# Eight expert tiles a loop turn on TensorE, with sixteen expert numbers loaded at once

## What was changed

TensorE's loop holds eight tiles a turn in both stages. Each turn begins with one load of sixteen numbers, two neighbouring groups of eight as they already lie in SBUF. Eight tiles instead of four stand ahead of the loop, so that it has 11 turns in place of 23 in the small stage and 2 in place of 5 in the large one. Buffers, semaphores and the other engines are as before.

```diff
-                def turn(j, u, e_gu, e_d, first=True, second=True, third=True, fourth=True):
+                def turn(j, u, e_gu, e_d, first=True, second=True, third=True, fourth=True, loads=None):
                     if first:
-                        pe.wait_ge(*S("loaded", 16 * (j // 4 + 1) if isinstance(j, int) else j4_loads, u))
+                        pe.wait_ge(*S("loaded", 16 * (j // 4 + 1) if isinstance(j, int) else loads, u))
...
-                ev, ed = experts(0, 0, 4), experts(row_d, 0, 4)
-                for j in range(4):
-                    turn(j, j, ev[j - 1] if j else None, ed[j - 3] if j == 3 else None,
+                ev, ed = experts(0, 0, 8), experts(row_d, 0, 8)
+                for j in range(8):
+                    turn(j, j % 4, ev[j - 1] if j else None, ed[j - 3] if j >= 3 else None,
                          second=j >= 1, third=j >= 2, fourth=j >= 3)
-                with pe.Fori(1, moe.tiles // 4) as q:
-                    j = q * 4
+                with pe.Fori(1, moe.tiles // 8) as q:
+                    j = q * 8
                     _, e = nc.values_load_multi_w_load_instructions(
-                        turn_experts[0:1].rearrange("p q u -> p (q u)")[:, bass.ds(q * 8, 8)], engines=PEe, min_val=0,
+                        turn_experts[0:1].rearrange("p q u -> p (q u)")[:, bass.ds(q * 16, 16)], engines=PEe, min_val=0,
                         max_val=moe.experts - 1, skip_runtime_bounds_check_because="routing clamps them")
-                    ev = e[0:4]
-                    ed = [nc.s_assert_within(v, 0, (moe.experts - 1) >> row_d, skip_runtime_bounds_check_because=
-                                             "they are halves of those experts") for v in e[4:8]]
-                    j4_loads = j * 4 + 16
-                    for u in range(4):
-                        turn(j + u, u, ev[u], ed[u])
+                    for u in range(8):
+                        at = u // 4 * 8 + u % 4
+                        turn(j + u, u % 4, e[at], nc.s_assert_within(
+                            e[at + 4], 0, (moe.experts - 1) >> row_d,
+                            skip_runtime_bounds_check_because="they are halves of those experts"), loads=j * 4 + 16 * (u // 4 + 1))
```

## The program it belongs to

```python
# layer 0 (N = 1024 tokens, E = 64, F = 64, K = 4)
g = silu(einsum('nd,edf->nef', flat, wg)); u = einsum('nd,edf->nef', flat, wu)
routed = einsum('ne,nef,efd->nd', comb, g * u, wd)
# layer 1 (T = 1024 tokens, E = 8, M = 512, K = 2)
for e in range(E):
    h = silu(x @ w0[e]) * (x @ w1[e])
    out = out + cw[:, e:e + 1] * (h @ wo[e])
```

## Baseline

| what | us |
|---|---|
| median of 3 runs | 1091.81 (1087.30 to 1095.37) |
| the profiled execution, own time | 1090.62 |
| its span | 1088.6 |
| TensorE matmul busy in the span | 793.0 (73%) |
| VectorE busy | 590.3 (54%) |
| ScalarE busy | 467.7 (43%) |
| GpSimd busy | 220.0 (20%) |
| granted TensorE clock, mean | 0.852 of full speed |

### Profiler output for the unedited kernel

The page is one execution under the profiler, slowest core; times in us unless marked ns, Lnnn a source line. Parts: engine busy times, 40 slices in busy tenths (PEclk is TensorE's granted clock), DMA queues, the critical chain, the costliest instruction groups (busy, mean ns, idle before and its releaser), DMA issues.

```text
span 1088.6 us, 17282 instructions
## 1 busy us (share of the span) xinstructions
PE 793.0 (73%) x4739; PEld 544.5 (50%) x4741; DVE 590.3 (54%) x2112; ACT 467.7 (43%) x1246; POOL 220.0 (20%) x232
## 2 busy tenths in 40 slices
PE   5897677767667888870788874779776634999970
PEld 3665445446555767760555643444443322666640
DVE  4557433545614665656667868667569430323327
ACT  1888443334113444430488770767576421111100
POOL 1210011000473666565000000000000033111122
PEclk9999799767797999995799996695898756999995
DMA  9950190000125555546000001900000002111003
GB/s 299 325 177 2 39 423 2 0 1 1 49 103 166 164 169 165 165 136 221 1 1 2 2 1 60 405 1 0 0 0 1 1 31 85 40 48 46 32 32 112
DMA packets 57860, 95.40 MB, mean 88 GB/s; under 512 B 6993, under 2 KB 49361, under 8 KB 56273
## 3 DMA queue, kind: packets, MB, share of 16 engines
q1 hardware_dynamic: 49200, 71.65, 20.1%
q0 software_dynamic: 8064, 22.08, 5.7%
q10 hardware_dynamic: 544, 1.05, 0.3%
HBM read 55.78 MB, written 38.97 MB: 87 GB/s over the span
## 4 chain that ended last, share of the span: by engine, by line
PE 54%; DVE 16%; ACT 12%; issue 10%; POOL 4%; DMA 3%; SPq 0%; DVEq 0%; ACTq 0%
PE psum L795 12%; PE psum L811 9%; PE psum L508 5%; POOL sorted_x L2199 4%; ACT expert_in L1393 3%; PE psum L1006 3%; PE psum L921 3%; PE psum L785 3%; PE psum L500 3%; PE psum L802 2%; PE psum L933 2%; PE psum L577 2%; PE psum L897 1%; PE psum L492 1%; PE psum L522 1%
## 5 line engine op out<-in xcount | busy, mean ns | idle before, releaser
L2207 POOL DMA_INDIRECT y_rows<-work x120 | 114.9, 958 | 197.7 <-DVE work L1818 182.4
L795 PE MATMUL psum<-expert_in,work 128*128 x576 | 148.8, 389 | 1.1 <-issue 1.1
L1794 DVE CAST work<-work 128x1 f32 (+1 forms) x120 | 18.5, 154 | 188.3 <-ACT work L1298 187.1
L811 PE MATMUL psum<-expert_out,work 128*128 x384 | 108.2, 395 | 1.2 <-DVE work L1818 0.7
L795 PEld LDWEIGHTS psum<-expert_in,work 128*128 128x128 f32 x576 | 87.1, 195 | 37.2 <-issue 36.5
L1290 ACT ACTIVATE work<-work 128x2 f32<-128x2 f32 x120 | 24.4, 203 | 165.3 <-PE psum L785 157.1
L785 PE MATMUL psum<-const,work 128*128 128x128 f32 x240 | 49.0, 287 | 54.4 <-DMA work<-sorted_x 38.2
L2142 POOL TENSOR_TENSOR work<-work,w_region 128x512 f32<-128x512 f32 x8 | 10.1, 1263 | 344.7 <-DVE y_acc L1567 205.4
L1468 ACT ACTIVATE work<-psum,work 128x256 f32<-128x256 f32 x128 | 70.9, 561 | 8.2 <-DVE work L2012 7.6
L811 PEld LDWEIGHTS psum<-expert_out,work 128*128 128x128 f32 x384 | 63.7, 191 | 13.1 <-issue 6.4
L785 PEld LDWEIGHTS psum<-const,work 128*128 128x128 f32 x240 | 32.5, 145 | 74.4 <-DMA work<-sorted_x 39.7
(11 more groups left out here) (247 smaller groups left out, 1628.9 us busy)
## 6 DMA issues: line engine op xcount, KB each, us to landing
expert_in<-in_expert_in SPq DMA_DIRECT2D x8, 2048.0 KB, 14.7
sorted_x<-expert_out SPq DMA_DIRECT2D x15, 1032.0 KB, 13.6
work<-sorted_x SPq DMA_DIRECT2D x120, 129.0 KB
expert_out<-in_expert_out SPq DMA_DIRECT2D x4, 2048.0 KB, 28.0
work<-y_rows SPq DMA_DIRECT2D x4, 1024.0 KB, 9.6
work<-y_rows SPq DMA_DIRECT2D x4, 512.0 KB, 5.4
y_rows<-work POOLq DMA_INDIRECT x120, 2.4
out<-x_res SPq DMA_DIRECT2D x2, 512.0 KB, 2.9
```

Source lines behind the costliest of these rows:

```text
L795: last = mm(dst, xgT[a][:, kc, :], w, start=kc == 0, stop=kc == 1)
L811: last = mm(bank[moe.y_banks[a]][:, 0:DIM], hidT[a][:, n * 128:(n + 1) * 128], w_d[:, bass.ds(e_d, 1), n, :], start=n == 0, stop=n == n_k - 1)
L2207: P.indirect_dma_start(out=y_rows[moe.stage], out_offset=bass.IndirectOffsetOnAxis(ap=y_to[:, j:j + 1], axis=0), in_=y_tile[j % 4], in_off ...
```

## On the chip

Run time went down by 0.73%.

| | before | after |
|---|---|---|
| median of 20 runs, us | 1090.80 (1087.30 to 1095.97) | 1088.22 (1074.29 to 1093.55) |
| mean of the 20, us | 1091.5 | 1085.6 |
| profiled execution, own time / span, us | 1090.62 / 1088.6 | 1089.37 / 1087.4 |
| TensorE busy, us | 793.0 | 793.9 |
| granted clock, mean of the span | 0.852 | 0.850 |

The ratio is 0.9927, 95% interval [0.9901, 0.9954], about 8 us less.

A forecast was written before the change was run, and what follows sets the result against it. TensorE was taken to bound the small stage, waiting at turn boundaries only for its own instructions. Boundaries falling from 23.0 to 19.8 us gave about 3 us off 1091.8, so 1088.5 us, range 1080 to 1099.

The forecast's parts named there:

- 3 were forecast: Small stage: 23 x 1.0 = 23.0 us before, 11 x 1.8 = 19.8 us after, a gain of about 3 us.
- The small stage is bound by TensorE, and its boundaries wait only for its own sequencer: Small stage: TensorE sets the pace and waits 0.81 us at the turn boundary shown, only for its own instructions.
- GpSimd and VectorE idle at the same boundaries: Small stage's boundaries: both engines idle there too, so neither takes the gain of about 3 us away.
- A boundary costs 1.0 us with eight numbers: Small stage before: about 0.8 us of waiting plus 0.2 us of slower first transposes at each turn boundary.
- A boundary costs 1.8 us with sixteen numbers: Small stage after: a load of sixteen takes about 1.5 us, making each of 11 boundaries 1.8 us.
- 0.1 us a number: Register load: estimated cost per number, from 742 ns for eight against about 346 ns for one to four.
- The load alone makes the gap: Small stage's boundary: the load of eight numbers, 742 ns in the median, is nearly the whole 0.81 us gap.
- The large stage gains nothing: Large stage: TensorE runs without a gap, as 1.89 us of queued down matmuls cover the load; no gain.
- Fetching instructions anew for a body twice as long, 1121 us: Loop's jump back: 13 turns each wait some 2.5 us, adding 32 us; chance of over 1% slower 0.15.

The follow-up runs named there:

- second comparison: The changed kernel run again, unaltered, beside the kernel before on the same chip: ratio 0.9960 [0.9912, 1.0008], means 1083.0 and 1091.0 us.

## Afterwards

### Why the prediction was right in its sign and range, and where a term was off

**Main cause.** The kernel became 0.7% faster (0.9927 [0.9901, 0.9954]; 5.9 us by the means of twenty executions each), and the part that the traces tie to the loop is 5.2 us in the small expert stage, 156.95 to 151.78 us. At a turn's boundary TensorE's sequencer does three things one after the other: it closes the loop and computes the address (0.48 us until the load starts), loads the expert numbers (0.75 us for eight, 1.33 us for sixteen), and starts the next transposes (0.16 us). Only what is longer than the 0.67 us of matmuls already handed over is seen as a gap. Halving the boundaries halves the loop's part and the fixed part of the loads; the part per number stays.

**That the kernel's time came out within 0.3 us of the forecast (1088.2 for 1088.5 us) is luck.** The stage gave 5.2 us where 3 were forecast, the program's start lost 1.9 us that nobody had forecast, and the part between the stages moves by more than either from one trace to the next.

**The small stage is bound by TensorE, and its boundaries wait only for its own sequencer: right.** With the load taken out of the loop, so that every turn multiplies with the first turn's experts and the amount of work stays the same, the stage fell from 156.95 to 136.4 us with four tiles a turn, and from 151.78 to 135.4 us with eight (one execution each). No other engine took the time over. That GpSimd and VectorE idle at the same boundaries isn't so at the gap shown, from 388.67 to 389.48 us: VectorE works until 389.37 and GpSimd until 389.40. But they had room, as these two kernels show.

**A boundary costs 1.0 us with eight numbers: right.** The load costs (156.95 - 136.4) / 23 = 0.89 us a turn, and the branch alone 0.08 us (the difference of 1.0 us between the two kernels without loads, over 12 branches). The middle of the stage, from the transposes of tile 16 to those of tile 88, gives the same: there eight tiles took 12.66 us before, with two boundaries, and 10.72 us with no load and one branch of 0.07 us, so a boundary cost (12.66 - 10.72 + 0.07) / 2 = 1.0 us. Some 0.73 us of it are the gap, the rest lies in the first matmuls behind it, which follow one another more slowly (0.43 us for 0.22).

**A boundary costs 1.8 us with sixteen numbers: too much; this is the term that was mis-sized.** The forecast took 0.1 us a number, from 742 ns for eight against the median of 346 ns of a mixed lot of loads of one, three and four numbers. That lot doesn't follow the count: in the kernel before, one number took 0.31 us, four took 0.33 to 0.53 us, and three took 0.92 to 0.99 us. Loads of eight and sixteen give (1332 - 742) / 8 = 74 ns, and doubling the numbers with four tiles a turn cost 65 ns a number in the stage. The boundary after the change costs (151.78 - 135.4) / 11 + 0.08 = 1.57 us. With the measured terms the sum is 23 x 0.97 - 11 x 1.57 = 5.0 us in place of 3; as these terms come from the same stage times, that the sum meets the 5.2 us is no check of them. The middle of the stage is one: eight tiles took 12.66 us there before and 12.21 us after, and 11 times the 0.45 us between them is about 5 us.

**The load alone makes the gap: only in part.** In the forecast the load's 742 ns were "nearly the whole gap" of 0.81 us. The start times in the traces tell what the gap is made of (medians of the small stage's boundaries from 350 to 480 us; the first column runs from the counter's step, or in the middle of a turn from the address computation, to the next transposes):

| kernel | sequencer, us | of it the load | matmuls handed over last, us | gap, us |
|---|---|---|---|---|
| four tiles, eight numbers (before) | 1.40 | 0.75 | 0.67 | 0.73 |
| eight tiles, sixteen numbers (the change) | 1.97 | 1.33 | 0.67 | 1.30 |
| four tiles, sixteen numbers | 1.95 | 1.31 | 0.67 | 1.27 |
| eight tiles, two loads of eight: at the boundary | 1.41 | 0.77 | 0.67 | 0.74 |
| the same, in the middle of the turn | 0.85 | 0.59 | 0.67 | 0.18 |
| no load in the loop, four tiles or eight | 0.51 | none | 0.67 | none |

So a load without a branch leaves a small gap, a branch without a load none, and together they leave the whole: 0.48 + 0.75 + 0.16 - 0.67 = 0.72 us with eight numbers, 0.48 + 1.33 + 0.16 - 0.67 = 1.30 us with sixteen. The Trainium skill, Advanced Engine Details and Errata, section Sequencer and Instruction Queues, describes the same order: engine instructions are pushed into a queue, and control instructions are executed by the sequencer itself. It adds that other engine instructions can be read and queued meanwhile; here the next transposes, which need none of the loaded numbers, started 0.15 to 0.16 us after the load's end at every boundary measured, so none went past it. Its section on control flow timing gives about 108 ns for compare-and-branch; the trace has 208 ns in the median, and the measurement decides.

**The large stage gains nothing: right, but not for the reason given.** It took 143.46 us before, 143.35 us after, and 143.4 to 143.5 us with no load in the loop. The forecast let the 1.89 us of down matmuls at the boundary cover the load, and the pair of lines it read (979.12 and 980.85 us) lies inside a turn. At a boundary of the kernel before the trace has:

```profile
L824 PEldq TENSOR_LOAD <-turn_experts x1: 591/591/591, 971.0 to 971.0; - x1
```

```profile
973.30 1.89 PE L811 MATMUL psum<-expert_out,work 128*128 x8
975.03 0.38 PE L785 MATMUL psum<-const,work 128*128 128x128 f32 x2
```

There is no gap, and the load starts 4.0 us ahead of its turn's transposes, while TensorE still works on the gate and up matmuls of the turn before. In all five turns it is 2.9 to 4.1 us ahead, far more than 1.89 us, so even a load of 1.3 us in each of five turns left no gap.

**Fetching instructions anew for a body twice as long, 1121 us: did not happen.** The instruction queues moved 53 packets in place of 52, and a boundary with eight tiles a turn and sixteen numbers (1.25 us of gap) isn't longer than one with four tiles and sixteen numbers (1.27 us), though a turn went from 66 to 127 instructions besides the matmuls, as the traces count them. The Trainium skill, Runtime: NRT & Kernel Launch, section on instruction fetch mechanics, says that a taken branch to a target outside the window held on the chip stalls on a fetch; no such stall shows in the rows here, neither with the short body nor with the long one.

**What stays open.** The profiled executions hold, besides the 5.2 us, 1.9 us lost at the program's start and a part between the two stages that took 424.8 us before and 426.9 and 420.5 us in two traces of the changed kernel. Stage and start together give 3.3 us, while the means of all executions differ by 5.9 us and, in a second comparison, 8.0 us (standard errors 1.4 and 2.0); the 3 to 5 us beyond them, some two standard errors each time, are not explained. Between the stages the time goes with the granted clock (413.5 us at 0.81 to 428.4 us at 0.76 over seven traces of all these kernels), and the kernel before ranges over 1076 to 1099 us too, with mean clocks from 0.871 to 0.842. Whether the change moves the odds of the higher clock isn't shown: 0.5% lies within both intervals measured ([0.9901, 0.9954] and [0.9912, 1.0008]).

### What to carry to other kernels

What a loop's turn costs is the sequencer's work at the boundary (branch, address, register loads) less the work that is already handed to the engine; so unroll where the matmuls of a tile are short (here 0.67 us were left at the boundary), and expect nothing where they are long and the sequencer runs ahead (2.9 us and more). A bulk register load has a part per number that unrolling doesn't take away; moving half of it into the middle of the turn, away from the branch, took 1.7 us more off this stage (151.8 to 150.1 us, one trace each), too little to be seen in the kernel's time. Read what a stage gained from the traces, as the kernel's time moves by more than that on its own. To price a loop's register load, move it ahead of the loop in a copy of the kernel: the difference is the ceiling (here 20 of 157 us, four times what doubling the turn brought).

### What the runs showed of the hardware beyond what was expected

The start of the program, which the change doesn't touch, is 1.8 us slower in all four traces of kernels with eight tiles a turn and in none of the three with four. The second batch of eight matmuls at 13 us, before the change and after it:

```profile
12.92 1.99 PE L500 MATMUL psum<-expert_in,w_region 128*128 128x256 f32 x8 [0.99 <-ACT expert_in L1176]
```

```profile
13.06 3.78 PE L500 MATMUL psum<-expert_in,w_region 128*128 128x256 f32 x8 [0.99 <-ACT expert_in L1175]
```

It takes 1.99 us in the one and 3.78 us in the other, as the first batch does in both (3.60 and 3.78 us), while the granted clock of the records is 1.00 (2.4 GHz) from 14 to 16 us in both. It is four traces against three, and the cause wasn't tried.

The same load of eight numbers from SBUF takes 0.59 us in the middle of a turn and up to 0.81 us at the boundaries of the same kernel's small stage (587 to 810 ns over 26 loads), and 0.59 to 0.61 us at the large stage's boundaries before the change; why isn't known. A compare-and-branch takes 207 to 226 ns when the loop goes on and 76 ns when it ends.
